# LayerNorm from the second sequence on with features in the partitions, scale and shift repeated by DMA

### What is the reference?

```python
xn = (x - mean(x)) / sqrt(var(x) + 1e-5)                    # per row, over 1024 features
q, k, v = split(xn @ w_qkv.T)                               # 512 wide each, one head
attn = softmax(causal(q @ k.T * 512**-0.5)) @ v @ w_out.T + b_out
wg, wu, wd = w_gate / 127, w_up / 127, w_down / 127         # int32 weights, hidden 3072
ffn = (silu(xn @ wg.T) * (xn @ wu.T)) @ wd.T
out = x + attn + ffn
```

### What was edited?

In sequences 1 to 3 the tokens of a row tile are dealt out otherwise (token 16p + t is row p of tile t), so that the [128, 16] tiles `rstd` and `nbias` are in token order when they are stored to DRAM. GpSimd stores both, waits, and loads each back to all 128 partitions (8 KB in each) over the tiles `p_buf` and `q_fm`. In the second half of the feed-forward stage the kernel then loads `x_t`, which has features in the partitions, in 16 chunks of 128 x 1024, and VectorE multiplies each by the repeated `rstd` (`scale_chunk`) and adds the repeated `nbias` (`shift_chunk`), writing `xn_fm`. `ln_apply`, `ln_transpose` and `ln_out` remain for the first sequence alone.

```diff
--- before.py
+++ after.py
2182.91 1.28 DVE L643 SCALAR_TENSOR_TENSOR res<-ps_s,bias,res 128x1024 f32<-128x1024 f32 x1 [11.25 <-PE ps_s L421] -104,9 +104,6 2182.91 1.28 DVE L643 SCALAR_TENSOR_TENSOR res<-ps_s,bias,res 128x1024 f32<-128x1024 f32 x1 [11.25 <-PE ps_s L421]
         if _kind in ("T", "LT"):
             BANK[(_s, _kind, _n)] = NBANK
             NBANK += TBANKS[_n] if _kind == "T" else 1
-    for _n in range(NT):
-        BANK[(_s + 1, "LT", _n)] = NBANK
-        NBANK += 1
 
 
 def build_nc():
2182.91 1.28 DVE L643 SCALAR_TENSOR_TENSOR res<-ps_s,bias,res 128x1024 f32<-128x1024 f32 x1 [11.25 <-PE ps_s L421] -125,6 +122,8 2182.91 1.28 DVE L643 SCALAR_TENSOR_TENSOR res<-ps_s,bias,res 128x1024 f32<-128x1024 f32 x1 [11.25 <-PE ps_s L421]
     scr_g = nc.dram_tensor("scr_g", [HB * 128, 1024], BF16, kind="Internal").ap()
     scr_u = nc.dram_tensor("scr_u", [HB * 128, 1024], BF16, kind="Internal").ap()
     scr_d = nc.dram_tensor("scr_d", [OB * 128, H], BF16, kind="Internal").ap()
+
+    scr_ln = nc.dram_tensor("scr_ln", [NSEQ, 2, 128, NT], F32, kind="Internal").ap()
 
     es = ExitStack()
     with es:
2182.91 1.28 DVE L643 SCALAR_TENSOR_TENSOR res<-ps_s,bias,res 128x1024 f32<-128x1024 f32 x1 [11.25 <-PE ps_s L421] -177,6 +176,11 2182.91 1.28 DVE L643 SCALAR_TENSOR_TENSOR res<-ps_s,bias,res 128x1024 f32<-128x1024 f32 x1 [11.25 <-PE ps_s L421]
         ps_u = es.enter_context(nc.psum_tensor("ps_u", [128, 1024], F32))
         ps_t = [es.enter_context(nc.psum_tensor(f"ps_t{i}", [128, 1024], BF16)) for i in range(2)]
 
+        scale_bc = p_buf[:].bitcast(F32)
+        bias_bc = q_fm[:].bitcast(F32)
+
         def pair(j, c0, n):
             if j < 2:
                 return ps_s[:, j * 1024 + c0: j * 1024 + c0 + n]
2182.91 1.28 DVE L643 SCALAR_TENSOR_TENSOR res<-ps_s,bias,res 128x1024 f32<-128x1024 f32 x1 [11.25 <-PE ps_s L421] -209,9 +213,13 2182.91 1.28 DVE L643 SCALAR_TENSOR_TENSOR res<-ps_s,bias,res 128x1024 f32<-128x1024 f32 x1 [11.25 <-PE ps_s L421]
         s_rstd = sem("rstd")
         s_ln = sem("ln")
         s_eps = sem("eps")
+        s_nm = sem("scaled_fm")
+        s_nf = sem("normal_fm")
         s_h = sem("h")
         s_o = sem("o")
 
+        s_lnst = sem("ln_stored")
+        s_bc = [sem(f"bc{i}") for i in range(2)]
         s_wq = [sem(f"wqkv{i}") for i in range(3)]
         s_wo = sem("wout")
         s_b = sem("bias")
2182.91 1.28 DVE L643 SCALAR_TENSOR_TENSOR res<-ps_s,bias,res 128x1024 f32<-128x1024 f32 x1 [11.25 <-PE ps_s L421] -264,12 +272,12 2182.91 1.28 DVE L643 SCALAR_TENSOR_TENSOR res<-ps_s,bias,res 128x1024 f32<-128x1024 f32 x1 [11.25 <-PE ps_s L421]
                 return x_first(n)
             return x_stage[:, (n % 2) * D:(n % 2 + 1) * D]
 
-        def wait_x(e, n, again):
+        def wait_x(e, n):
             s, ti = n // NT, n % NT
             if s == 0:
                 e.wait_ge(s_x0[ti], 16)
             else:
-                e.wait_ge(s_x[ti % 2], 16 * ((s - 1) * 16 + again * 8 + ti // 2 + 1))
+                e.wait_ge(s_x[ti % 2], 16 * ((s - 1) * 16 + ti // 2 + 1))
 
 
         def ln_step(n):
2182.91 1.28 DVE L643 SCALAR_TENSOR_TENSOR res<-ps_s,bias,res 128x1024 f32<-128x1024 f32 x1 [11.25 <-PE ps_s L421] -299,6 +307,7 2182.91 1.28 DVE L643 SCALAR_TENSOR_TENSOR res<-ps_s,bias,res 128x1024 f32<-128x1024 f32 x1 [11.25 <-PE ps_s L421]
                 nun = s * NU
                 if s:
                     e.wait_ge(s_o, 2 * OB * s)
+                    e.wait_ge(s_nf, 16 * s)
                 for g, kind, n in STEPS[s]:
                     if kind == "S":
                         i = s * NT + n
2182.91 1.28 DVE L643 SCALAR_TENSOR_TENSOR res<-ps_s,bias,res 128x1024 f32<-128x1024 f32 x1 [11.25 <-PE ps_s L421] -336,7 +345,7 2182.91 1.28 DVE L643 SCALAR_TENSOR_TENSOR res<-ps_s,bias,res 128x1024 f32<-128x1024 f32 x1 [11.25 <-PE ps_s L421]
                         b = nun % 2
                         if nun >= 2:
                             e.wait_ge((s_ua, s_uv)[b], (nun - 2) // 2 + 1)
-                        if kind == "K" and n == 0:
+                        if kind == "K" and n == 0 and s == 0:
                             banks_done(e, ln_bank(s * NT + 4 * g + 3) + 1)
                         if kind != "AV" and g == 0 and s == 0 and n == 0:
                             e.wait_ge(s_wq[("K", "Q", "V").index(kind)], 16)
2182.91 1.28 DVE L643 SCALAR_TENSOR_TENSOR res<-ps_s,bias,res 128x1024 f32<-128x1024 f32 x1 [11.25 <-PE ps_s L421] -393,9 +402,6 2182.91 1.28 DVE L643 SCALAR_TENSOR_TENSOR res<-ps_s,bias,res 128x1024 f32<-128x1024 f32 x1 [11.25 <-PE ps_s L421]
                                                   xn_fm[:, dc * T + t0: dc * T + t0 + 512],
                                                   start=(dc == 0), stop=(dc == DC - 1))
                             mm.then_inc(s_full, 1)
-
-                        if hf and s + 1 < NSEQ and hb % 3 == 2:
-                            ln_transpose((s + 1) * NT + hb // 3)
                     for ob in range(OB):
                         n = f * OB + ob
                         e.wait_ge(s_wd[n % 3], 16 * (n // 3 + 1))
2182.91 1.28 DVE L643 SCALAR_TENSOR_TENSOR res<-ps_s,bias,res 128x1024 f32<-128x1024 f32 x1 [11.25 <-PE ps_s L421] -424,9 +430,6 2182.91 1.28 DVE L643 SCALAR_TENSOR_TENSOR res<-ps_s,bias,res 128x1024 f32<-128x1024 f32 x1 [11.25 <-PE ps_s L421]
                                               start=False, stop=(hc == HB - 1))
                         mm.then_inc(s_down, 1)
 
-                        if hf and s + 1 < NSEQ:
-                            ln_transpose((s + 1) * NT + 8 + ob)
-
 
         def prog_scalar(e):
             def ln_std(n, cols):
2182.91 1.28 DVE L643 SCALAR_TENSOR_TENSOR res<-ps_s,bias,res 128x1024 f32<-128x1024 f32 x1 [11.25 <-PE ps_s L421] -443,15 +446,18 2182.91 1.28 DVE L643 SCALAR_TENSOR_TENSOR res<-ps_s,bias,res 128x1024 f32<-128x1024 f32 x1 [11.25 <-PE ps_s L421]
             def ln_apply(n):
                 ti = n % NT
                 e.wait_ge(s_ln, ln_step(n) + 1)
-                wait_x(e, n, 1)
+                wait_x(e, n)
                 if n >= 2:
 
                     e.wait_ge(s_tr, ln_bank(n - 2) + 1)
                 e.activation(xn_stage[:, (n % 2) * D:(n % 2 + 1) * D], x_row(n),
                              AF.Identity, scale=rstd[:, ti: ti + 1], bias=nbias[:, ti: ti + 1]).then_inc(s_xn, 1)
-                if n >= NT and ti < NT - 2:
-                    e.wait_ge(s_xn, n + 1)
-                    e.dma_start(out=x_row(n + 2), in_=x_in[(n + 2) // NT, (n + 2) % NT]).then_inc(s_x[n % 2], 16)
+
+            def load_chunk(s, k):
+
+                e.wait_ge(s_nf, 16 * (s - 1) + k - 1)
+                e.dma_start(out=x_stage[:, (k % 2) * 1024:(k % 2 + 1) * 1024],
+                            in_=x_t[s, k // 8, k % 8]).then_inc(s_x[k % 2], 16)
 
             def ln_out(n):
                 b = ln_bank(n)
2182.91 1.28 DVE L643 SCALAR_TENSOR_TENSOR res<-ps_s,bias,res 128x1024 f32<-128x1024 f32 x1 [11.25 <-PE ps_s L421] -509,25 +515,18 2182.91 1.28 DVE L643 SCALAR_TENSOR_TENSOR res<-ps_s,bias,res 128x1024 f32<-128x1024 f32 x1 [11.25 <-PE ps_s L421]
                                      AF.Silu, scale=DEQ).then_inc(s_sil, 1)
                         if not hf and s + 1 < NSEQ and hb == 18:
                             ln_std((s + 2) * NT - 1, slice(0, NT))
-                        if hf and s + 1 < NSEQ:
-                            if hb % 3 == 1:
-                                ln_apply((s + 1) * NT + hb // 3)
-                            elif hb % 3 == 0 and hb:
-                                ln_out((s + 1) * NT + hb // 3 - 1)
+                        if hf and s + 1 < NSEQ and hb % 3 == 0 and hb:
+                            load_chunk(s + 1, hb // 3 + 1)
                     if hf and s + 1 < NSEQ:
-                        ln_apply((s + 1) * NT + 8)
-                        ln_out((s + 1) * NT + 7)
-                        for ob in range(OB):
-                            if ob < OB - 1:
-                                ln_apply((s + 1) * NT + 9 + ob)
-                            ln_out((s + 1) * NT + 8 + ob)
+                        for k in range(9, 16):
+                            load_chunk(s + 1, k)
 
 
         def prog_vector(e):
             def ln_stats(n):
                 ti = n % NT
                 xs = x_row(n)
-                wait_x(e, n, 0)
+                wait_x(e, n)
                 o = (n % 2) * 12
                 if n >= 2:
                     e.wait_ge(s_ag, n - 1)
2182.91 1.28 DVE L643 SCALAR_TENSOR_TENSOR res<-ps_s,bias,res 128x1024 f32<-128x1024 f32 x1 [11.25 <-PE ps_s L421] -551,6 +550,22 2182.91 1.28 DVE L643 SCALAR_TENSOR_TENSOR res<-ps_s,bias,res 128x1024 f32<-128x1024 f32 x1 [11.25 <-PE ps_s L421]
                     e.wait_ge(s_tr, b + 1)
                     e.tensor_copy(xn_fm[:].rearrange("p (c t) -> p c t", c=DC)[:, :, ti * 128: ti * 128 + 128],
```

(52 more changed lines are left out.)

### Where does the old version spend its time?

The page is one execution under the profiler, slowest core; times in us unless marked ns, Lnnn a source line. Parts: engine busy times, 40 slices in busy tenths (PEclk is TensorE's granted clock), DMA queues, the critical chain, the costliest instruction groups (busy, mean ns, idle before and its releaser), DMA issues.

```text
span 2891.8 us, 34566 instructions; the slowest of 8 cores (2884.2 to 2891.8 us)
## 1 busy us (share of the span) xinstructions
PE 2767.0 (96%) x13664; PEld 1292.3 (45%) x13664; DVE 677.3 (23%) x981; ACT 517.3 (18%) x621; POOL 45.3 (2%) x92
## 2 busy tenths in 40 slices
PE   6886999999998999999999899999999989999998
PEld 3443444444444444444444444444444444444443
DVE  4532311111143331112124342111112421111111
ACT  3431110221133110022113211012212321101100
POOL 1000000000000000000000000000000000000000
PEclk9998999999999999999999999999999999999999
DMA  6997524343300462333410054334250003242422
GB/s 165 118 119 154 188 83 145 113 146 120 110 1 1 124 203 74 135 114 120 159 64 1 16 167 150 106 124 132 92 192 15 1 30 106 66 164 71 126 70 98
DMA packets 100779, 302.15 MB, mean 104 GB/s; under 512 B 11472, under 2 KB 11472, under 8 KB 99536
## 3 DMA queue, kind: packets, MB, share of 16 engines
q1 hardware_dynamic: 83952, 221.29, 24.1%
q0 software_dynamic: 10624, 56.63, 9.5%
q10 hardware_dynamic: 6048, 22.02, 2.4%
HBM read 289.41 MB, written 52.43 MB: 118 GB/s over the span
## 4 chain that ended last, share of the span: by engine, by line
PE 93%; issue 2%; DVE 1%; ACT 1%; another core or an unknown queue 1%; DMA 1%; SPq 0%; DVEq 0%; ACTq 0%; POOL 0%; POOLq 0%
PE ps_s L391 31%; PE ps_s L421 17%; PE ps_u L391 15%; PE ps_u L421 6%; PE ps_u L350 4%; PE ps_u L363 4%; PE ps_s L314 4%; PE ps_u L354 4%; PE ps_u L358 3%; PE ps_s L413 3%; PE ps_u L413 1%; PE ps_t L292 1%; PE ps_t L329 1%; DMA res<-x_in 1%
## 5 line engine op out<-in xcount | busy, mean ns | idle before, releaser
L421 PE MATMUL ps_s<-kv,wd_buf 128*128 128x512 bf16 x2304 | 505.1, 379 | 0.0
L391 PE MATMUL ps_s<-xn_fm,wg_buf 128*128 128x512 bf16 x2048 | 465.3, 380 | 22.0 <-DMA wg_buf<-scr_g 21.8
L391 PE MATMUL ps_s<-xn_fm,wu_buf 128*128 128x512 bf16 x2048 | 462.9, 379 | 0.0
L421 PEld LDWEIGHTS ps_s<-kv,wd_buf 128*128 128x128 bf16 x2304 | 225.5, 98 | 271.8
L508 ACT ACTIVATE sil_buf<-ps_s 128x1024 bf16<-128x1024 f32 x128 | 131.1, 1024 | 1119.2 <-PE ps_s L391 1119.2
L391 PEld LDWEIGHTS ps_s<-xn_fm,wg_buf 128*128 128x128 bf16 x2048 | 199.7, 98 | 260.0 <-issue 26.1
L391 PEld LDWEIGHTS ps_s<-xn_fm,wu_buf 128*128 128x128 bf16 x2048 | 200.4, 98 | 241.6
L622 DVE SCALAR_TENSOR_TENSOR kv<-ps_s,sil_buf 128x1024 bf16<-128x1024 f32 x128 | 156.7, 1225 | 562.9 <-PE ps_s L391 562.7
L391 PE MATMUL ps_u<-xn_fm,wg_buf 128*128 128x512 bf16 x1024 | 231.5, 379 | 0.0
L391 PE MATMUL ps_u<-xn_fm,wu_buf 128*128 128x512 bf16 x1024 | 231.5, 379 | 0.0
L643 DVE SCALAR_TENSOR_TENSOR res<-ps_s,bias,res 128x1024 f32<-128x1024 f32 x48 | 61.6, 1284 | 521.4 <-PE ps_s L421 521.4
(11 more groups left out here) (76 smaller groups left out, 1405.4 us busy)
## 6 DMA issues: line engine op xcount, KB each, us to landing
wg_buf<-scr_g SPq DMA_DIRECT2D x192, 256.0 KB, 2.9
wu_buf<-scr_u SPq DMA_DIRECT2D x192, 256.0 KB, 3.0
wd_buf<-scr_d SPq DMA_DIRECT2D x64, 768.0 KB, 4.4
res<-x_t SPq DMA_DIRECT2D x64, 512.0 KB, 4.0
out<-res POOLq DMA_DIRECT2D x64, 512.0 KB, 3.7
x_stage<-x_in SPq DMA_DIRECT2D x56, 512.0 KB, 4.2
x_stage<-x_in ACTq DMA_DIRECT2D x42, 512.0 KB, 3.4
scr_g<-w_gate POOLq DMA_DIRECT2D x6, 1024.0 KB, 66.4
```

The source lines that it names most:

```text
L391: mm = e.matmul(pair(j, th * 512, 512), buf[:, (hb % 4) * 1024 + dc * 128: (hb % 4) * 1024 + dc * 128 + 128], xn_fm[:, dc * T + t0: dc * T ...
L421: mm = e.matmul(pair(ob % 3, th * 512, 512), wd_buf[:, (n % 3) * H + hc * 128: (n % 3) * H + hc * 128 + 128], h_ap(hc, th * 512, 512), sta ...
```

### How long did it take before?

| quantity | value |
|---|---|
| device time, three runs | 2895.65, 3247.0, 3399.04 us |
| device time of the profiled execution | 2893.35 us |
| its span, slowest core (all cores) | 2891.8 us (2884.2 to 2891.8) |
| busy share of TensorE matmul, VectorE, ScalarE, GpSimd | 96%, 23%, 18%, 2% |
| share of the ending chain on TensorE | 93% |
| granted TensorE clock, mean of each core | 0.985 to 0.988 of full speed |
| DMA traffic | 302.15 MB, mean 104 GB/s |
| busy tenths of TensorE in 40 slices | `6886999999998999999999899999999989999998` |

### What did the forecast say?

TensorE, busy without a gap where the change acts, was taken to bound the kernel; 45 groups at 0.44 us save 19.8 us and added work costs nothing, so 2893.4 - 19.8 = 2874 us, range 2862 to 2886 us.

### What happened to the run time?

The kernel now needs 0.71% less time.

| | before | changed |
|---|---|---|
| device time, undisturbed executions | 2893.35 (profiled), 2895.65, 2896.24 us | 2875.71 (profiled), 2877.06, 2878.09 us |
| span of the slowest core | 2891.8 us | 2874.1 us |
| spans of all cores | 2884.2 to 2891.8 us | 2869.0 to 2874.1 us |

The ratio is 0.9929, with a 95% interval of 0.9901 to 0.9957: faster by 0.7%, clear of the noise and inside 2% (the middle times of the table alone give 0.9936). Both kernels also have slower executions, 2918.88, 3247.0 and 3399.04 us before and 3338.64 and 3415.45 us changed, in which, where the cores are listed, those of one die show a lower granted clock, and the times compared here leave them out.

The account below looks back on a forecast made before the run.

Parts of the forecast that it names:

- The price of a group: Second feed-forward half, sequences 0 to 2: each group of eight transposes takes 0.44 us from TensorE's stream, not the shown 0.61 us.
- 45 groups of 48: Of 48 removed transpose groups, 16 in each of three sequences, 45 count: 45 x 0.44 = 19.8 us, 0.7% of the time.
- The last group of a sequence: Already free: after it TensorE waits 1.41 us for VectorE's last residual addition, and that wait stays.
- All that is added costs nothing: Work moved to engines with slack costs nothing as long as it is never late; no time was added for it.
- What was said of VectorE: Its added multiply and addition cost about 2.5 us a chunk in a 12.5 us down step, before the residual addition.
- The loads of x: As many and as large as before, each issued one step before its use and landing in 3.4 us.
- A chance of 0.95: Whole kernel: chance given to a time within 2%; faster by over 2% had 0.02, slower by over 2% 0.03.
- The rival: Late loads delay VectorE's residual additions, stalling TensorE 6 us in 24 down steps: 144 us, near 3018 us; over 2% slower: 0.03.

### Why was the prediction nearly right, and which step missed?

**The main cause.** The kernel became 0.7% faster because 384 transposes left the instruction stream of TensorE, which bounds it. With these transposes put back into the changed kernel, waiting for nothing and read by nobody, it took 2896.1 us, 0.9999 of the kernel before. With seven of eight taken out of the kernel before, and all copies and normalising kept, it took 2879.0 us, 0.9936. So neither the hand-overs between the engines nor the relief of ScalarE is needed for the gain.

**The price of a group: right.** The prediction read 0.44 us for a group of eight transposes, from its start to the start of the next matmul, and not the 0.61 us listed as its duration. The second-half gate stretches, with eight groups each, fell from 169.33 to 165.76 us, 0.446 us a group. With 0.61 us the sum would have been 27 us. The Trainium skill, Perfetto Trace Analysis, section Tensor Engine Instruction (MATMUL, LD_WEIGHTS), says that the end of a TensorE instruction in a profile is computed and not observed; the trace agrees, as the listed end of the group lies 0.17 us behind the start of the next matmul on the same engine. The Trainium skill, TensorE: Matmul & The Clock Gate, section Back-to-back issue gap, has two figures for 128 columns: for a matmul by itself 2.5 ns plus the columns over 2.4, which is an estimate of 56 ns, and 81 ns as sustained beside weight loads. The trace has 0.446 us / 8 = 56 ns in a stream of weight loads and matmuls, so it agrees with the first and not with the second.

**45 groups of 48: nearly right.** The last group of a sequence was called free, since it ran inside TensorE's wait for the last residual addition of VectorE, before which the next sequence cannot start. That wait grew from 1.41 to 1.75 us when the group went, so the group was worth about 0.1 us (a stretch with eight down steps fell by 3.23 us, of which seven groups are 3.12). The stretches that lost transposes gave 20.4 us, against 19.8 us forecast.

**All that is added costs nothing: the step that missed, though by little.** The forecast said that work which goes to engines with slack costs nothing as long as it is never late, and put it at zero. It looked at the waits of TensorE and not at the end of the program. The last eight down steps with the end of the program take 110.3 us instead of 109.0. Of these 1.3 us, 1.0 is DRAIN, the closing instruction of GpSimd, which takes 7.95 us instead of 6.92: GpSimd now issues twelve DMAs more, for the repeated scale and shift. With the same DMAs issued by ScalarE, DRAIN was 6.92 us and the stretch 109.0 us again. The rest lies between the last residual addition and DRAIN and went with it.

What was said of VectorE held for the change itself. With more passes added in the down steps, until VectorE was busy for 79 of 90 us where the change has it at 25, these stretches stayed at 98.6 us. That was on one chip; on another, with VectorE's new work tripled, they took 98.6 to 101.1 us because TensorE's granted clock fell for some microseconds, without a new wait. The loads of x were said to be issued one step before their use and to land in 3.4 us. They took 4.6 us, and were issued 10.9 us or more ahead of their multiply (about 21 us in most down steps), so they stayed hidden.

**The time.** 2893.4 - 19.8 = 2874 us was forecast, and 2875.7 to 2878.1 us was measured, 2877.06 in the middle. The forecast started from the profiled execution, 2893.35 us, the fastest of three with 2895.65 us in the middle. From the middle one, with the gain and the end as measured, the sum is 2895.65 - 20.4 + 1.3 = 2876.6 us, within the spread of the changed kernel's executions. So 2.3 us of the miss are the start value and 1.3 us the end of the program, and 0.6 us were made up by a larger gain. The first sequence took 1.9 us more in the profiled executions, which no run ties to the change: on one chip the same stretch took 380.5 us in the kernel before with its later transposes cut, whose first sequence is untouched, and 379.7 us in the changed kernel with the transposes put back. A chance of 0.95 was given to a time within 2%. But a change within 2% is not the same as no change: the 20 us taken from the bounding engine show as 0.7%, with an interval that ends at 0.9957.

**The rival.** The prediction's way to a slow kernel was that late loads hold back VectorE and with it TensorE, 6 us in each of 24 down steps, 144 us in all. None of it happened: TensorE shows no wait for a residual addition in a down step.

### What carries over to other kernels?

Where one engine is busy without a gap, an instruction taken from its stream is worth the distance from its start to the start of the next one, times the places where no wait would have hidden it. Work moved to an engine that idles for two thirds of a step cost nothing here, and on one chip nothing was lost even with that engine busy for 79 of 90 us. Then look at the end of the program: here the closing DRAIN of GpSimd grew by 1.0 us with twelve more DMAs issued by it, however early they had run. In this kernel the helper DMAs belong on ScalarE's queue and not on GpSimd's.

### What did the runs show of the hardware that was not expected?

- GpSimd's closing DRAIN took 6.92 us after 84 DMAs issued by GpSimd and 7.95 us after 96, that is 82 to 83 ns for each in both (6.92 / 84 and 7.95 / 96), though the twelve new ones had been issued over 1000 us before. With two counts alone this price is an estimate. Issued by ScalarE, they added nothing (6.92 us; ScalarE's own DRAIN was 1.04 us, and 1.03 before). The Trainium skill, DMA: Bandwidth & Descriptors, section SWDGE vs HWDGE vs iDMA, says that descriptors for GpSimd's DMAs are written by software on that engine and those for ScalarE's by hardware; the two DRAINs fit that split, but no run shows what DRAIN does in its time. Whether DMAs or their packets count (10624 and 11680) was not told apart.
- With VectorE's added work tripled, TensorE's granted clock fell on one chip from full speed (2.4 GHz) to 0.81 of it, between its two levels of 1.2 and 2.4 GHz, for 4 to 5 us at a time, on four cores and only in the down steps with added work; TensorE was busy without a gap before and during the fall. Two more executions there, without a trace, have mean clocks of 0.984 on cores of the same four. On another chip the same kernel, and one with VectorE busy for 79 of 90 us, kept 1.00 in these steps. The cause is open.
